# Attention and routing kernel: one projection per head pair with a DMA crossing, next pair's maxima first, denominators from four 32-column parts

## The chip, the cores and the metric

One core of one Trainium2 chip runs the whole program. The metric is device time in microseconds (us) of one launch, as the median of several; smaller is better.

## The reference

The input is x of 16 sequences x 512 tokens x 256 features. After a layer norm, two branches start from the same xn: attention and a routed feed-forward network. The output is x + attention + feed-forward.

```python
h = layer_norm(xn) * ln_scale + ln_bias
c_q, c_kv = h @ w_down_q.T, h @ w_down_kv.T              # 128 latent features each
q, k, v = c_q @ w_up_q.T, c_kv @ w_up_k.T, c_kv @ w_up_v.T   # 16 heads of 64
e, o = q[..., 0::2], q[..., 1::2]                        # the same for k
q = interleave(e * cos - o * sin, e * sin + o * cos)
attn = softmax(q @ k.T / 8);  out = (attn @ v) @ w_out.T + xn
# routing: for each of 8 experts in turn, the 1024 best of the tokens not yet taken
# feed-forward: each expert's 1024 rows through gelu(h @ w1 + b1) @ w2 + b2
```

## The kernel before, in words

The program has three stages. The first (layer norm, routing scores, rounding of the weights) and the last (feed-forward by expert, with indirect DMAs) frame the attention stage, which the change is about. Attention runs over 16 sequences, two in a loop body (even, odd); a sequence runs over 8 pairs of heads (`p`, and `g` counts pairs over all sequences). Every engine has its own instruction stream, in an order written out by hand in its `body`, and semaphores are all that links them.

Data is held transposed: a pair's q and k are tiles of 128 partitions (2 heads x 64 features) x 512 tokens. A float32 value is split into a rounded part and the rest, and products are built from those: a projection is three matmuls (`mm3`, L434). Because the rotation mixes neighbouring features, there are two projections each for q and k, one with plain and one with swapped weight columns ("qA", "qB", "kA", "kB", L471). Each goes to the one shared PSUM bank `xb` (`at_mixed`), VectorE multiplies it by cos or sin into `rot` (`rotate`, L872), and GpSimd adds the halves to `qr` and `kr` (`sum_q`, `sum_k`). ScalarE rounds them into `qC` and `kA`, and copies the rounded q and k a second time so that the scores' correction terms can be stacked over 128 rows (`rounded`, `rounded_k`, L653 to L671). VectorE and GpSimd subtract the rounded from the full value (`k_rest`, `q_rest`).

For every pair there are then:
- four maxima (`maxima` L483 on TensorE, `reduce` L868 on VectorE, 128 x 1024 each) over the one two-bank tile `mb`. They give each query's maximum of its rounded scores. `maxima_rows` turns the eight columns of maxima into rows, and `row_maxima` (L881) writes them, through a diagonal mask `own`, into 8 rows of `qD`, which the score product subtracts.
- four score tiles (`scores` L503) in a ring of two PSUM tiles, `exps` on ScalarE (L673), and `times_v` (L518).
- the denominators: GpSimd adds two pairs of key tiles (`add_half` L1007, into `halves`), TensorE sums each over the partitions with a matrix of ones, 64 columns wide per head (L534), VectorE transposes, inverts, transposes back (`den_rows`, `reciprocals`) and multiplies (`normalise`).

The pipeline is staggered: in the iteration of pair p the scores of p run, the maxima of p+1, the projections of p+2, and the normalisation of p-1. Routing for an expert is spread over the 16 pairs of two sequences as small VectorE operations: `route_first` (L827) and `route_second` (L840) once a pair, and a sum over partitions on TensorE (`total`, L538), which also uses `xb`. The uses of `xb` are numbered in `x_order` (L358), and each waits until the use before it has been read. At p = 4 and 5 the next sequence's rows are transposed and its latents `cl` computed (`transpose_z`, `latents`; `normed`, `latent` on ScalarE; `rest` on GpSimd). After pair 7 come 64 matmuls of the output projection (L557) into `mb`, and then the next sequence's values (`values`, L463).

SP's queue does nothing within a pair: three DMAs a sequence, for the rows read and stored.

## Time and profile before

| | us |
|---|---|
| median of 3 runs (3346.75 to 3351.81) | 3350.7 |
| the profiled execution | 3334.88 |
| its span, first to last instruction | 3333.1 |
| PE busy (matmuls) | 2860.1 (86%) |
| DVE busy | 2280.7 (68%) |
| ACT busy | 1463.4 (44%) |
| POOL busy | 1447.2 (43%) |

PE is TensorE's matmul row and PEld its weight loads; DVE, ACT and POOL are VectorE, ScalarE and GpSimd; SPq is SyncE's queue. Matmuls are pipelined, so one lasts longer than the distance to the next one's start, and the distances are what counts. The granted clock is the share of TensorE's full clock that it was given; mean of the run 0.962. Attention lies from about 195 to 2900 us of the span, as 16 sequences of about 170 us.

### The profile page before, as it was taken

The numbers are of one execution on the slowest core, as the hardware profiler recorded it, in microseconds if no ns is written. First come the engines' busy times: TensorE is split into PE (matmuls) and PEld (weight loads), VectorE is DVE, ScalarE is ACT, GpSimd is POOL, SyncE is SP. The second block draws the span as 40 slices with busy tenths as digits, with TensorE's granted clock in tenths as the row PEclk, the third lists the DMA queues.
The fourth block names the chain that finished last, engine by engine and source line by source line (L and its number), as shares of the span: only waits on it lengthen the run. The fifth ranks groups of instructions, "written<-read, shape, count | busy, mean of one in ns | idle before, by whom it ended". The sixth has DMA issues, their size and how long they took to land. (4 is left out here: it accounts for less than half of the span.)

```text
span 3333.1 us, 40785 instructions
## 1 busy us (share of the span) xinstructions
PE 2860.1 (86%) x12466; PEld 1791.9 (54%) x12466; DVE 2280.7 (68%) x3558; ACT 1463.4 (44%) x1959; POOL 1447.2 (43%) x913
## 2 busy tenths in 40 slices
PE   3578888888888898889888989898889899789998
PEld 1244545454545454545454545454545555478887
DVE  4458685868685858586868586867677666456665
ACT  3445353535444545454544444535354545233332
POOL 2135353435353534343534343444444566544432
PEclk8779999999999999999999999999999999889999
DMA  6300000000000000000000000000000000043331
GB/s 233 139 0 7 13 7 14 7 13 7 14 7 13 7 14 7 13 7 14 7 13 1 21 1 13 7 10 11 7 13 7 13 7 13 16 132 100 126 114 39
DMA packets 77828, 100.81 MB, mean 30 GB/s; under 512 B 16688, under 2 KB 60592, under 8 KB 77360
## 3 DMA queue, kind: packets, MB, share of 16 engines
q1 hardware_dynamic: 67248, 72.97, 6.7%
q0 software_dynamic: 10368, 25.21, 2.4%
q8 instruction: 109, 1.79, 0.2%
q14 instruction: 103, 0.84, 0.1%
HBM read 64.57 MB, written 33.59 MB: 29 GB/s over the span
## 5 line engine op out<-in xcount | busy, mean ns | idle before, releaser
L1012 POOL TENSOR_TENSOR at_halves<-at_probs 128x1024 f32<-128x1024 f32 x256 | 608.1, 2376 | 531.6 <-ACT at_probs L678 438.4
L678 ACT ACTIVATE at_probs<-at_ring 128x1024 f32<-128x1024 f32 x512 | 511.7, 1022 | 628.9 <-PE at_ring L514 628.9
L870 DVE TENSOR_REDUCE at_mx<-at_maxima 128x2 f32<-128x1024 f32 x512 | 618.5, 1208 | 96.8 <-PE at_maxima L496 96.4
L496 PE MATMUL at_maxima<-at_kA,at_qC 128*128 128x512 f32 x1024 | 374.1, 448 | 149.9 <-DVE at_mx L870 121.7
L524 PE MATMUL at_out<-at_probs,at_V 128*64 128x512 f32 x2048 | 490.9, 600 | 0.0
L513 PE MATMUL at_ring<-at_qC,at_kA 128*128 128x512 f32 x1024 | 431.2, 421 | 1.1 <-issue 0.5
L514 PE MATMUL at_ring<-at_qD,at_kB 72*128 72x512 f32 x1024 | 415.3, 406 | 0.0
L991 POOL TENSOR_TENSOR at_qD<-at_qr,at_qC 64x512 fp32r<-64x512 f32 x128 | 184.4, 1440 | 462.4 <-ACT at_kA L665 462.1
L861 DVE TENSOR_TENSOR at_kA<-at_kr,at_kA 64x512 fp32r<-64x512 f32 x256 | 192.9, 754 | 245.7 <-ACT at_kA L665 227.5
L496 PEld LDWEIGHTS at_maxima<-at_kA,at_qC 128*128 128x128 f32 x1024 | 170.7, 197 | 289.2 <-DVE at_mx L870 160.1
L998 POOL TENSOR_TENSOR at_qr<-at_rot 128x512 f32<-128x512 f32 x128 | 164.2, 1283 | 285.1 <-DVE at_rot L878 285.1
L513 PEld LDWEIGHTS at_ring<-at_qC,at_kA 128*128 128x128 f32 x1024 | 200.6, 196 | 145.7 <-issue 97.0
L665 ACT CAST at_kA<-at_kr 64x512 fp32r<-64x512 f32 x256 | 157.9, 617 | 264.7 <-POOL at_kr L1005 262.7
L524 PEld LDWEIGHTS at_out<-at_probs,at_V 128*64 128x64 f32 x2048 | 136.0, 137 | 237.8 <-issue 220.4
L534 PE MATMUL at_mixed<-at_halves,ones 128*64 128x512 f32 x1024 | 241.6, 592 | 0.0
L688 ACT COPY at_V<-at_ring 128x1024 f32<-128x1024 f32 x64 | 64.9, 1014 | 389.5 <-PE at_ring L438 389.5
L557 PE MATMUL at_maxima<-at_wo,at_oT 128*128 128x256 f32 x1024 | 225.3, 381 | 0.0
L514 PEld LDWEIGHTS at_ring<-at_qD,at_kB 72*128 72x128 f32 x1024 | 201.0, 196 | 41.1
L878 DVE TENSOR_TENSOR at_rot<-at_mixed,at_cos 128x512 f32<-128x512 f32 x256 | 176.9, 691 | 58.4 <-PE at_mixed L438 52.7
L557 PEld LDWEIGHTS at_maxima<-at_wo,at_oT 128*128 128x128 f32 x1024 | 193.2, 190 | 38.6 <-issue 13.0
L1234 PE MATMUL ff_ps_o<-ff_w,ff_hh 128*128 128x256 f32 x1536 | 201.6, 283 | 9.1 <-DVE ff_hh L1325 9.1
L1234 PEld LDWEIGHTS ff_ps_o<-ff_w,ff_hh 128*128 128x128 f32 x1536 | 197.5, 188 | 19.8 <-DVE ff_hh L1325 11.4
(165 smaller groups left out, 4739.0 us busy)
## 6 DMA issues: line engine op xcount, KB each, us to landing
rows_scratch<-ln_zb SPq DMA_DIRECT2D x16, 1024.0 KB, 8.6
at_zr<-rows_scratch SPq DMA_DIRECT2D x32, 512.0 KB, 3.4
ff_raw<-in_w SPq DMA_DIRECT2D x16, 1024.0 KB, 8.2
ln_x<-in_x SPq DMA_DIRECT2D x16, 512.0 KB, 3.4
rows_scratch<-at_zr SPq DMA_DIRECT2D x16, 512.0 KB, 3.0
raw_wq<-in_wq SPq DMA_DIRECT2D x1, 1024.0 KB
raw_wk<-in_wk SPq DMA_DIRECT2D x1, 1024.0 KB
at_wo<-in_woT SPq DMA_DIRECT2D x1, 1024.0 KB
```

The source lines that it names most:

```text
L496: last = T.matmul(mb[:, i], qC[:, par, head, q * P:(q + 1) * P], kA[:, par, head], start=True, stop=True)
L513: T.matmul(slot[:, head], kA[:, par, head, keys], qC[:, par, head], start=True, stop=False)
L514: last = T.matmul(slot[:, head], kB[0:DH + MROWS, par, head, keys], qD[0:DH + MROWS, par, head], start=False, stop=True)
L524: last = T.matmul(po[head * DH:(head + 1) * DH], V[:, kt, h * DH:(h + 1) * DH], probs[:, p % 2, kt, head], start=(kt == 0), stop=(kt == TQ ...
L534: last = T.matmul(xb[head * DH:(head + 1) * DH], t["ones"][:, 0:DH], halves[:, half, head], start=(half == 0), stop=(half == 1))
L557: last = T.matmul(mb[:, q // 2, (q % 2) * D:(q % 2 + 1) * D], oT[:, p, q * P:(q + 1) * P], wo[:, p], start=(p == 0 and q % 2 == 0), stop=( ...
L678: A.activation(probs[:, p % 2, kt], ring[ring_local(b, "S", p, kt) % 2][:], ACT.Exp, scale=SCALE).then_inc(ring_read, 1)
L861: V_.tensor_tensor(kA[o, par, head], kr[s], kA[s, par, head].bitcast(F32), ALU.subtract).then_inc(alo_ready, 1)
L870: V_.tensor_reduce(mx[:, 2 * j:2 * j + 2], mb[:], AX.X, ALU.max, negate=True).then_inc(m_read, 1)
L991: G.tensor_tensor(qD[0:DH, p % 2, 0], qr[0:DH], qC[0:DH, p % 2, 0].bitcast(F32), ALU.subtract).then_inc(qlo_ready, 1)
L1012: G.tensor_tensor(halves[:, half], probs[:, p % 2, 2 * half], probs[:, p % 2, 2 * half + 1], ALU.add).then_inc(halves_added, 1)
L1234: last = T.matmul(acc(q), xx, ww, start=(f == 0 and m == 0 and q % 2 == 0), stop=(f == NF - 1 and m == 2), skip_group_check=True)
```

## The change

- q and k are projected once a pair each (`wq`, `wk` lose the swapped half). `rotate` is one VectorE instruction that reads `xb` twice and multiplies it by cos and by sin (`turns`), 128 x 1024. The sin half then crosses to the neighbouring partition with two DMAs from SP (odd to even rows, even to odd), and GpSimd adds it.
- The second copies by ScalarE become two DMAs per head (`stack`). Rounding for pair p+2 comes at the end of pair p instead of at the start of the next iteration.
- The eight rows of maxima are copied by ScalarE (`maxima_copied`) and laid into one row of `qD` by one DMA (`spread_maxima`). `row_maxima` and its mask go; the score product has 65 rows where it had 72.
- TensorE's order in a pair starts with the maxima of the next pair; k is projected before q. The last maxima come just before `times_v`, the sum of routing counts just before the last maxima, after `latents` at p = 5.
- `add_half` goes. Denominators are four parts of 32 columns (head x key-tile parity), summed by a small matmul with the matrix `merge` after the transposition, as a further use of `xb`.
- VectorE's order changes accordingly; the rests of pair p+2's first head come at the end of the pair, the pair's `q_rest` between the last two maxima.

```diff
+            def cross(n, what, g):
+                w, done, summed = (0, q_crossed, qr_ready) if what == "q" else (1, k_crossed, kr_ready)
+                sp.wait_ge(x_read, n + 1)
...
+                sp.dma_start(crossed[0::2, w], rot[1::2, w, 1]).then_inc(done, 16)
+                sp.dma_start(crossed[1::2, w], rot[0::2, w, 1]).then_inc(done, 16)
+            def stack(g, p, head):
...
+                sp.wait_ge(hi_ready, 2 * g + head + 1)
+                sp.sem_inc(reload, 1)
+                sp.dma_start(qC[o, par, head].bitcast(F32), qC[s, par, head].bitcast(F32)).then_inc(q_stacked[head], 16)
+                sp.dma_start(kB[0:DH, par, head].bitcast(F32), kA[s, par, head].bitcast(F32)).then_inc(k_stacked[head], 16)
+            def spread_maxima(g, p):
+                sp.wait_ge(m_copied, g + 1)
...
+                for p in range(PAIRS):
+                    g = PAIRS * b + p
+                    if not last or p + 1 < PAIRS:
+                        stack(g + 1, p + 1, 0)
+                    spread_maxima(g, p)
+                    if not last or p + 1 < PAIRS:
+                        stack(g + 1, p + 1, 1)
+                    if not last or p + 2 < PAIRS:
+                        for what in ("k", "q"):
+                            cross(x_at(xs, (what, p + 2)), what, g + 2)
...
                 if j % 2 == 0:
                     pe.wait_ge(alo_ready, 2 * g + head + 1)
+                    pe.wait_ge(q_stacked[head], 16 * (g + 1))
...
+                for half in range(TQ // 2):
                     for head in range(2):
-                        last = T.matmul(xb[head * DH:(head + 1) * DH], t["ones"][:, 0:DH], halves[:, half, head],
-                                        start=(half == 0), stop=(half == 1))
+                        for j in range(2):
+                            r = 32 * (2 * head + j)
+                            last = T.matmul(xb[r:r + 32], t["ones"][:, 0:32], probs[:, p % 2, 2 * half + j, head],
+                                            start=(half == 0), stop=(half == TQ // 2 - 1))
                 last.then_inc(x_full, 1)
+            def den_merged(xs, p):
+                pe.wait_ge(x_read, x_at(xs, ("sum", p)))
+                T.matmul(xb[:, 0:S // 32], t["merge"][:], rec[:, ::32], start=True, stop=True).then_inc(x_full, 1)
...
+                    mxs(0)
+                    proj("k")
                     scores(b, g, p, 0)
+                    mxs(1)
                     scores(b, g, p, 1)
-                    mxs(0)
-                    proj("qA")
-                    mxs(1)
+                    proj("q")
                     scores(b, g, p, 2)
-                    proj("qB")
                     mxs(2)
+                    if p:
+                        den_merged(xs, p - 1)
                     scores(b, g, p, 3)
...
                     if p == 5 and not last:
                         latents(b + 1, ring_at(b, "c"))
+                    if ("total", p) in X[xs[1]]:
+                        total(xs, i, p)
+                    mxs(3)
+                    for kt in range(TQ - 1):
+                        times_v(b, g, p, kt)
+                    if nxt:
+                        maxima_rows(g + 1)
...
+                    if after:
+                        rounded(g + 2, p + 2, 0, ring_at(b, "S", p, TQ - 1) + 1)
+                    if nxt:
+                        maxima_copied(g + 1)
+                    if after:
+                        rounded(g + 2, p + 2, 1, None)
...
                     if p:
                         den_rows(xs, g - 1, p - 1)
+                    if nxt:
+                        k_rest(g + 1, p + 1, 1)
                     red(0)
-                    turn("qA")
+                    turn("k")
+                    red(1)
+                    turn("q")
                     if p:
                         reciprocals(xs, g - 1, p - 1)
-                    red(1)
-                    if p:
                         normalise(b, last, g - 1, p - 1)
-                    turn("qB")
                     red(2)
-                    turn("kA")
                     if ("total", p) in X[xs[1]]:
                         take_total(xs, p)
+                    if nxt:
+                        q_rest(g + 1, p + 1)
                     red(3)
-                    turn("kB")
-                    if nxt:
-                        row_maxima(g + 1, p + 1)
+                    if ahead:
+                        k_rest(g + 2, p + 2, 0)
```

## Rows read from the trace of the kernel before

**Rows 1.** The page, part 1: busy us (share of the span) and instructions.
```profile
PE 2860.1 (86%) x12466; PEld 1791.9 (54%) x12466; DVE 2280.7 (68%) x3558; ACT 1463.4 (44%) x1959; POOL 1447.2 (43%) x913
```

**Rows 2.** Busy time by stretch: us from:to, length, engines busy, PEclk, DMA share, GB/s.
```profile
892.00:898.40 6.40, 4.75 (x11) 3.20 (x11) 4.34 (x5) 3.98 (x6) 2.67 (x2) 0.50 0.00 0
944.94:962.67 17.73, 15.28 (x65) 8.32 (x63) 15.74 (x25) 8.95 (x13) 8.55 (x5) 1.00 0.00 0
981.40:1002.84 21.44, 18.52 (x78) 10.50 (x76) 15.60 (x25) 11.27 (x16) 11.91 (x7) 1.00 0.01 2
2618.35:2634.91 16.56, 15.22 (x62) 8.12 (x61) 12.56 (x17) 8.96 (x13) 12.30 (x9) 1.00 0.01 1
```

**Rows 3.** Timeline of PE: start us, us, line, shapes, count, idle before and its releaser.
```profile
891.23 0.73 PE L496 MATMUL at_maxima<-at_kA,at_qC 128*128 128x512 f32 x2 [1.43 <-DVE at_kA L861]
...
955.86 0.38 PE L544 MATMUL at_mixed<-at_rt_cnt,ones 128*128 128x7 f32 x2 [0.86 <-DVE at_rot L878]
...
956.65 0.39 PE L436 MATMUL at_mixed<-at_cl,at_wk 128*128 128x512 f32 x1
956.88 0.39 PE L437 MATMUL at_mixed<-at_cl,at_wk 128*128 128x512 f32 x1
...
958.33 2.80 PE L524 MATMUL at_out<-at_probs,at_V 128*64 128x512 f32 x12
960.96 1.89 PE L534 MATMUL at_mixed<-at_halves,ones 128*64 128x512 f32 x8
962.67 1.03 PE L524 MATMUL at_out<-at_probs,at_V 128*64 128x512 f32 x4
```

**Rows 4.** Timeline of DVE, in the same pair and the two after it.
```profile
956.28 0.17 DVE L732 COPY at_rt_tot<-at_mixed 128x7 f32<-128x7 f32 x1 [0.55 <-PE at_mixed L544]
956.85 1.23 DVE L870 TENSOR_REDUCE at_mx<-at_maxima 128x2 f32<-128x1024 f32 x1 [0.40 <-PE at_maxima L496]
...
958.70 1.22 DVE L884 TENSOR_TENSOR at_qD<-at_maxima,at_own 8x1024 fp32r<-8x1024 f32 x1
...
960.79 1.70 DVE L763 TENSOR_TENSOR at_rt_ge<-at_rt_v,at_rt_cand 128x448 f32<-128x448 f32 x1
...
967.54 0.69 DVE L878 TENSOR_TENSOR at_rot<-at_mixed,at_cos 128x512 f32<-128x512 f32 x1
...
978.53 0.63 DVE L763 TENSOR_TENSOR at_rt_ge<-at_rt_v,at_rt_cand 128x448 f32<-128x448 f32 x1
```

**Rows 5.** Timeline of POOL: the rest of q's first head, at two places.
```profile
890.53 1.78 POOL L991 TENSOR_TENSOR at_qD<-at_qr,at_qC 64x512 fp32r<-64x512 f32 x1 [26.41 <-ACT at_kA L665]
...
960.74 1.26 POOL L991 TENSOR_TENSOR at_qD<-at_qr,at_qC 64x512 fp32r<-64x512 f32 x1 [0.73 <-ACT at_kA L665]
```

**Rows 6.** Groups by line: count | busy us, mean ns | idle before and its releasers.
```profile
L1012 POOL TENSOR_TENSOR at_halves<-at_probs 128x1024 f32<-128x1024 f32 x256 | 608.1, 2376 | 531.6 <-ACT at_probs L678 438.4 <-PE at_mixed L438 92.6
...
L1005 POOL TENSOR_TENSOR at_kr<-at_rot 128x512 f32<-128x512 f32 x128 | 162.6, 1270 | 92.9 <-DVE at_rot L878 92.9
...
L665 ACT CAST at_kA<-at_kr 64x512 fp32r<-64x512 f32 x256 | 157.9, 617 | 264.7 <-POOL at_kr L1005 262.7
...
L986 POOL TENSOR_TENSOR at_cl<-at_h,at_cl 128x1024 fp32r<-128x1024 f32 x16 | 37.8, 2364 | 60.0 <-ACT at_cl L651 60.0
```

**Rows 7.** DMA issues: transfer, queue, count, KB each, median us from issue to landing.
```profile
at_zr<-rows_scratch SPq DMA_DIRECT2D x32, 512.0 KB, 3.4
...
ff_b<-in_b SPq DMA_DIRECT2D x8, 128.0 KB, 4.2
...
ident<-in_ident SPq DMA_DIRECT2D x1, 64.0 KB, 1.8
```

**Rows 8.** Timeline of SP's queue, the second of a row of DMAs.
```profile
1.19 0.42 SPq L1410 DMA_DIRECT2D before<-in_before  x1
```

**Rows 9.** Timeline of PE: where the output projections of two sequences running start.
```profile
867.54 14.08 PE L557 MATMUL at_maxima<-at_wo,at_oT 128*128 128x256 f32 x64
...
1039.40 14.08 PE L557 MATMUL at_maxima<-at_wo,at_oT 128*128 128x256 f32 x64
```

More of the change, by code:

```diff
@@ L380, in x_uses @@
         def x_uses(i, odd, last):
[L382 removed]
+            before = 4 + (X_EVEN + X_ODD) * i + ((X_EVEN_LAST if last else X_EVEN) if odd else 0)
             return before, ("odd" if odd else "even") + ("_last" if last else "")
@@ L426, in _ @@
             sp.sem_inc(res_stored, STORED0)
+            for p in range(2):
+                for j, what in enumerate(("k", "q")):
+                    cross(2 * p + j, what, p)
+                if p == 0:
+                    for head in range(2):
+                        stack(0, 0, head)
             each_pair(sp, body)
@@ L601, in body @@
                             earlier(xs, i, j)
-                    for kt in range(TQ - 1):
-                        times_v(b, g, p, kt)
-                    denominators(b, xs, g, p)
+                    denominators(b, xs, p)
                     times_v(b, g, p, TQ - 1)
                 g = PAIRS * b + PAIRS - 1
-                pe.wait_ge(m_rows, g + 1 if last else g + 2)
+                pe.wait_ge(m_copied, g + 1 if last else g + 2)
                 for p in range(PAIRS):
+                    if p == 3:
+                        den_merged(xs, PAIRS - 1)
                     out_pair(b, p)
@@ L615, in _ @@
             for p in range(2):
-                for j, what in enumerate(("qA", "qB", "kA", "kB")):
-                    project(4 * p + j if p + j else None, what, p, 0)
+                for j, what in enumerate(("k", "q")):
+                    project(2 * p + j if p + j else None, what, p, 0)
             for j in range(4):
@@ L651, in latent, with maxima_copied @@
                 A.copy(cl[:, 0], h32[:]).then_inc(chi_ready, 1)
+            def maxima_copied(g):
+                act.wait_ge(mt_full, g + 1)
+                if not (isinstance(g, int) and g == 0):
+                    act.wait_ge(m_rows, 16 * g)
+                A.copy(mrows[:], mb[0:MROWS, 0, 0:P]).then_inc(m_copied, 1)
             def rounded(g, p, head, ring_done):
                 par, s = p % 2, slice(head * DH, (head + 1) * DH)
-                o = slice((1 - head) * DH, (2 - head) * DH)
                 if head == 0:
@@ L661, in rounded @@
                 A.copy(qC[s, par, head], qr[s])
-                A.copy(qC[o, par, head], qr[s])
                 if head == 0:
@@ L665, in rounded @@
                 A.copy(kA[s, par, head], kr[s]).then_inc(hi_ready, 1)
-            def rounded_k(p):
-                par = p % 2
-                for head in range(2):
-                    last = A.copy(kB[0:DH, par, head], kr[head * DH:(head + 1) * DH])
-                last.then_inc(kb_ready, 1)
             def exps(b, g, p, kt):
@@ L691, in body @@
                     nxt = not last or p + 1 < PAIRS
-                    done = ring_at(b, "V") if p == 0 else ring_at(b, "S", p - 1, TQ - 1) + 1
-                    if nxt:
-                        rounded(g + 1, p + 1, 0, done)
-                        rounded(g + 1, p + 1, 1, None)
-                        rounded_k(p + 1)
+                    after = not last or p + 2 < PAIRS
                     exps(b, g, p, 0)
@@ L976, in _ @@
                 reduce(0, j)
-            row_maxima(0, 0)
+            k_rest(1, 1, 0)
             each_pair(dve, body)
```

178 lines of the change are left out of this document (84 added, 94 removed).

## The prediction, made before the changed kernel ran

> **What bounds the kernel now.** I read the page's busy shares first: PE is busy 86% of the span, no other engine near it [rows 1]. Then the busy time by stretch, for one pair in steady state: it lasts 17.73 us, with PE busy 15.28 and DVE busy 15.74 [rows 2]. So inside a pair neither engine is full and both are nearly so. The timelines show why: the two alternate. The maxima tile `mb` and the bank `xb` are single, so a matmul waits for the last VectorE read and the next read waits for that matmul: PE stands still 0.86 us for a rotation [rows 3], DVE 0.55 us for the counts and 0.40 us for the maxima [rows 4]. A pair without routing takes 16.56 us with DVE busy 12.56 and PE still 15.22 [rows 2]: taking 3.2 us from DVE alone gave 1.2. The change takes from both. A whole routed sequence takes 1039.40 - 867.54 = 171.9 us [rows 9]; the pair of p = 5 takes 21.44 [rows 2], as latents are made there.
>
> **TensorE, part by part.** Removed: six projection matmuls, 0.23 apart (956.65 to 956.88) [rows 3]: 1.4 us. Added: the merge, a two-instruction matmul of 16 columns, about what the routing sum's two instructions cost, 0.24. The denominators keep 64-column instructions' work but in 32-column pieces: before, 8 instructions in 962.67 - 960.96 = 1.71 us [rows 3], two heads side by side, so 0.43 for each if it were alone. After, 16 instructions in four parts side by side: 16 x 0.43 / 4 = 1.71, no change. No row shows four at once; if they only overlap in twos it is 3.4, if not at all 6.9. I take 1.71, as the two-part row shows full overlap and the weights to load are half as wide; 3.4 stays in the range. PE is then busy 15.28 - 1.4 + 0.2 = 14.1 us a pair by the same view (about 13 in start-to-start distances).
>
> The Trainium skill (TensorEngine Tiling (Array Packing), Key Properties) has a rule against this part: changing the tiling mode drains the engine. By the rows, passing from `times_v`'s last group (962.67) to 128-column scores costs at most 0.1 us, and two such passages more would lie in a stretch where PE runs ahead of DVE (below), so the sum doesn't change; if they lay on the path at 0.3 us a pair, the result would be some 38 us later.
>
> **VectorE.** Removed: `row_maxima`, 1.22 [rows 4]; four rotations of 0.69 [rows 4] become two of 128 x 1024 out of PSUM, for which the nearest rows (1.22 for the 8 x 1024 product, 1.23 for the reduction) give 1.22: 2.76 to 2.44, 0.32 less. One more thing is in the 15.74: the comparison of routing takes 1.70 when GpSimd's `q_rest` starts just before it (960.74 against 960.79) and 0.63 when not [rows 4, 5]. Where DVE starts first, GpSimd is the one that waits (1.78 instead of 1.26) [rows 5]. So two-input SBUF operations of the two don't run together, and who is first wins. DVE without such collisions: 15.74 - 1.22 - 0.32 - 1.07 = 13.1 us.
>
> What DVE waits for in the new order, laid out by these durations: (1) After the rotation of q it wants the merge, which comes only behind that rotation: 0.6, as the routing count showed (0.55) [rows 4]. (2) `q_rest` comes about 4.5 us after the start of q's rotation, while GpSimd's `sum_q` (1.27 [rows 6]) is running: +0.75. (3) `k_rest` of the first head meets GpSimd's `q_rest`, released by the same semaphore but while DVE is still in the last reduction: +0.8. (4) Gaps between dependent routing steps, 0.2. Together 13.1 + 0.6 + 0.75 + 0.8 + 0.2 = **15.5 us a routed pair**, against 17.73. PE follows with room: after the start of the last maxima (0.47) come `times_v` (2.63), the row transposition (0.2), the denominators (1.71) and the last `times_v` (0.95), 5.9 us [rows 3], and the next pair's first maxima are only needed about 7.9 us after, so 2 us of PE are free; another gap of about 1.8 us is left before the last maxima. The routing counts at their new place take 0.24 of that gap, so cost nothing. If the cover goes they cost 0.24.
>
> **ScalarE and GpSimd.** ScalarE loses four copies of 0.62 [rows 6] and gains one of 8 x 128, under 0.4; GpSimd loses two additions of 2.38 [rows 6]. Neither is on the path; their worth is that the rounding can follow at once.
>
> **The DMA path.** SP issues nine DMAs a pair, 0.46 apart (0.42 each plus the gap) [rows 8], 4.1 us of issuing in 15.5. A landing is 1.8 us for 64 KB and 3.4 for 512 KB [rows 7]; these are 128 KB, between SBUF and SBUF, which no row shows, so 1.3 to 4.2 (the 128 KB row, queued behind others) are the ends and I take 2.05, nearest to the 64 KB row. The loop: rotation of q 1.22, SP wakes 0.2, second crossing 0.46, landing 2.05, to GpSimd 0.25, sum 1.27, two roundings 1.25: `hi_ready` 6.7 us after the rotation began. DVE comes to `k_rest` at 7.15, so 0.4 is spare. Then the stacking, 2.2, to 8.9; the first maxima need it at 11.3, 2.4 spare. The row of maxima is copied right after its transposition and lands some 1.2 us before the first scores. By the Trainium skill (DMA: Bandwidth & Descriptors, Anatomy of one DMA) a fixed 2.0 us plus the bytes at 436 GB/s would be 2.3 for 128 KB, an estimate; the spare 0.4 takes that in, and the sum stays.
>
> Queued behind SP's waits: at the end of a sequence SP waits for `out_done` before it stores, and the next sequence's stacking and maxima row stand behind the store. The values' 6 us cover them, with about 1 us left.
>
> **One new stall.** The new sequence's latents reach `proj("k")` at p = 6. On ScalarE, `latent` now stands behind the roundings and the copy of the maxima: it starts about 4.9 us after the last maxima of p = 5, two copies take 2.1, GpSimd's rest 2.36 [rows 6]: ready at 9.4, wanted at 6.4, with scores and all else of PE behind it. After what DVE has spare this is +2.7 us. Latents before the last maxima add 1.05 at p = 5 (2.8 in a gap of 1.8). Pair 1 gets +0.7, as pair 0 is short (7.2 from first to last maxima) and its DMA loop isn't.
>
> **The sum.** From last maxima to last maxima: pair 0 with the output projection (14.1 [rows 9]) and the values (24 matmuls at 0.23 and short waits, 6): 5.9 + 14.1 + 6 + 7.2 = 33.2; pairs 1 to 7: 7 x 15.5 + 0.7 + 1.05 + 2.7 = 113; together 146.1. PE's clock fell to 0.50 for 6.4 us behind a gap of 1.43 at the sequence's start [rows 2, 3]; that gap goes, but the stall of p = 6 is longer, so I add 2.5: 148.6, against 171.9: 23.3 less. The unrouted pairs of the last two sequences go from 16.56 to about 13.5 (13.1 less routing's 2.2 is under PE's 13, plus waits), 7 x 3 = 21 a sequence. In all 14 x 23.3 + 2 x 21 = 368. Stages one and the start: half the weights of q and k to split, rotations fewer, DMA waits more: 5 less. Span 3333.1 - 373 = 2960, execution 2962. The median shown stands 15.8 us above the profiled execution, so **2978 us**, 11% faster.
>
> **Rivals.**
> (a) No collisions: DVE's rests miss GpSimd's additions. Speaks for it that small shifts decide who is first [rows 5]; against, that (3) is released by one event. 14.9 a pair (the DMA loop and the merge then hold), 0.6 x 7.5 x 16 = 72 less: 2906.
> (b) The four parts overlap only in twos: PE +1.7, of which the 2 us of room takes part, and later waits add up to 1.15 a pair: 128 x 1.15 = 147: 3125. The two-part row speaks against it [rows 3].
> (c) The clock. Each pair has a gap of about 1.8 us where before a steady pair had none over 0.9; behind one of 1.43 a stretch ran at the lower level [rows 2, 3]. If each pair has such a stretch, with 4.75 busy in 6.4, PE loses 2.4 to 3 and has 2 spare: 1 us a pair, 3106. Against it: PE is busy nearly as much as before.
> (d) Landings of 4.2 us: stacking ends 8.85 + 0.15 + 4.2 = 13.2 instead of 11.3: +1.9 for 7 pairs, 16 times: 213, so 3190. The page's 128 KB row [rows 7] speaks for it, the 64 KB and 512 KB rows against.
> (e) Slower than before: the same loop, crossing plus stacking through one in-order SP queue, becomes the bound. It takes two landings a pair; all the gain is gone at 18.8 us a pair, which is a landing of 4.9 us. At 6 us: +5.5 x 112 = 616, 3590. The 3.4 us of the 512 KB row speaks against it [rows 7].
> (f) It doesn't do what it says: what is removed was hidden. Then 3350; PE and DVE both lose work in every pair, so hardly.
>
> **How the numbers follow.** Forecast 0.52 (2930 to 3040), (a) 0.12, (b) 0.10, (c) 0.13, (d) 0.07, (e) 0.04, (f) 0.02. The range reaches from (a) to (b) with a margin, 2890 to 3145. A difference within 0.2% is no change that a measurement can tell. Faster 0.94, same 0.01, slower 0.05.
>
> **What would show it.** Steady pairs of 15.5 us with DVE busy over 90%; L763 back at 0.63 and `q_rest` of DVE near 1.4; a PE gap of about 1.8 us before the last maxima, released by DVE's reduction; 16 denominator instructions in 1.7 us; crossings that land in about 2 us; a PE gap of about 3 us at p = 6 released by GpSimd's rest of `cl`. I am wrong if maxima wait for a DMA, if the denominators take over 2.5 us, or if steady pairs show a clock under 0.9.

## The result and the profile after

The changed kernel takes 3249.8 us (median of 4 runs, 3245.5 to 3254.7) against 3351.3 for the kernel before beside it: ratio 0.971, 95% interval 0.969 to 0.974. It is 3% faster; 11% was forecast, and the time lies above the forecast's range of 2890 to 3145 us. Its profiled execution took 3254.68, span 3252.8.

The page's part 1, against [rows 1]:

```profile
PE 2807.8 (86%) x12978; PEld 1713.7 (53%) x12978; DVE 2105.6 (65%) x3174; ACT 1174.9 (36%) x1575; POOL 871.4 (27%) x657
```

The work went as planned: DVE lost 175 us and POOL 576. PE lost only 52, though six projection matmuls a pair at 0.23 us are 177 us less: the `times_v` matmuls, unchanged in number, went from 490.9 us busy (L524 before) to 624.9 (L575). Where that comes from stands in the stretches, against [rows 2]: first two neighbouring steady pairs, then the first 6.6 us of the second and what follows them, then two routed sequences, then the last two intervals from one output projection to the next.

```profile
1011.58:1028.69 17.11, 14.26 (x68) 7.35 (x68) 14.13 (x22) 7.32 (x10) 4.69 (x4) 0.98 0.35 106
1028.69:1047.00 18.31, 16.82 (x67) 8.15 (x67) 13.81 (x21) 6.63 (x9) 4.31 (x3) 0.83 0.20 58
1028.60:1035.20 6.60, 6.51 (x15) 1.83 (x15) 4.96 (x12) 1.14 (x2) 3.02 (x2) 0.52 0.17 40
1035.20:1048.00 12.80, 11.00 (x57) 6.66 (x56) 9.92 (x13) 5.50 (x7) 1.29 (x1) 1.00 0.20 62
...
984.58:1145.01 160.43, 145.96 (x648) 82.29 (x647) 112.15 (x165) 61.67 (x81) 38.85 (x26) 0.93 0.22 63
1145.01:1308.80 163.79, 145.97 (x647) 83.29 (x645) 115.42 (x175) 61.65 (x81) 38.62 (x26) 0.93 0.22 62
2442.12:2625.61 183.49, 150.76 (x635) 85.94 (x633) 96.97 (x114) 61.16 (x81) 66.45 (x55) 0.87 0.29 55
2625.61:2810.96 185.35, 143.61 (x589) 80.29 (x587) 83.88 (x93) 52.12 (x67) 59.57 (x54) 0.86 0.19 43
```

With nearly the same instructions, PE is busy 14.26 us in one pair and 16.82 in the next, and the difference is the clock: 0.52 over 6.6 us, 1.00 behind them. A stretch at the lower clock is called cold from here on. A sequence takes 160.4 or 163.8 us, in turn, at a mean clock of 0.93, where 148.6 was forecast. Before, they took in turn 169.4 and some 172 us, not 171.9 each as the forecast read from [rows 9]:

```profile
1039.40:1208.80 169.40, 149.91 (x616) 88.53 (x614) 124.21 (x189) 79.64 (x105) 74.55 (x42) 0.98 0.03 10
1208.80:1380.96 172.16, 149.53 (x614) 87.68 (x612) 125.67 (x199) 79.62 (x105) 74.67 (x42) 0.98 0.03 10
```

The last two intervals (161.2 and 149.6 us in the trace before) are 183.5 and 185.4: there the change costs 58 us. The timeline of PE shows where the clock falls, and the last row, of DVE, what waits for it:

```profile
1011.58 0.73 PE L546 MATMUL at_maxima<-at_kA,at_qC 128*128 128x512 f32 x2 [0.26 <-DVE at_mx L933]
1012.24 2.79 PE L575 MATMUL at_out<-at_probs,at_V 128*64 128x512 f32 x12
1014.97 0.27 PE L551 MATMUL at_maxima<-ident,at_mx 128*8 128x128 f32 x1
1015.17 1.92 PE L587 MATMUL at_mixed<-at_probs,ones 128*32 128x512 f32 x16
1017.03 1.08 PE L575 MATMUL at_out<-at_probs,at_V 128*64 128x512 f32 x4
...
1028.69 1.22 PE L546 MATMUL at_maxima<-at_kA,at_qC 128*128 128x512 f32 x2 [1.81 <-DVE at_mx L933]
1029.84 5.34 PE L575 MATMUL at_out<-at_probs,at_V 128*64 128x512 f32 x12
...
1047.30 0.73 PE L546 MATMUL at_maxima<-at_kA,at_qC 128*128 128x512 f32 x2 [1.80 <-DVE at_mx L933]
...
1064.58 0.73 PE L546 MATMUL at_maxima<-at_kA,at_qC 128*128 128x512 f32 x2 [1.80 <-DVE at_mx L933]
...
1082.19 0.73 PE L546 MATMUL at_maxima<-at_kA,at_qC 128*128 128x512 f32 x2 [0.93 <-DVE at_mx L933]
1082.85 2.79 PE L575 MATMUL at_out<-at_probs,at_V 128*64 128x512 f32 x12
...
1037.30 0.72 DVE L948 STREAM_TRANSPOSE at_rec<-at_mixed 128x512 f32<-128x512 f32 x1 [1.91 <-PE at_mixed L587]
```

The forecast gap of 1.8 us ahead of the last maxima is there, and behind it the clock is at its lower level (1.2 GHz) for the twelve `times_v` matmuls: 5.34 or, in the two pairs that follow, 4.49 us instead of 2.79. This is so in five of a sequence's eight pairs (p = 1, 2, 3, 6 and 7); at p = 4 (1082.19) the gap is 0.93 and they take 2.79. The sixteen denominator instructions take 1.92 for the 1.89 of eight before [rows 3], so four 32-column parts do run side by side.

By the distance from one transposition of the maxima to the next, the iterations take (sequence from 985 us on): p = 0 33.5, p = 1 20.1, p = 2 and 3 17.3, p = 4 15.9, p = 5 17.4, p = 6 21.7, p = 7 17.2, and p = 0 of the next, even, sequence 37.8. (The transposition stands behind `times_v`, so p = 4 looks short only because its own `times_v` ran at full speed, 1.7 us less than those of p = 3; from last maxima to last maxima, 1064.58 to 1082.19, that iteration takes 17.6.) The transfers (page part 6, against [rows 7]) land as forecast:

```profile
at_crossed<-at_rot SPq DMA_DIRECT2D x512, 128.0 KB, 2.0
at_qC<-at_qC SPq DMA_DIRECT2D x256, 128.0 KB, 2.2
at_kB<-at_kA SPq DMA_DIRECT2D x256, 128.0 KB, 2.4
```

### The profile page after: what moved, and what is told of

It reads as the page before. It is cut to its first block and busy times, and to the rows that moved or that the text cites. A ratio compares the mean times of both kernels' runs of the same rounds, so it can differ in the third digit from the quotient of the medians.

```text
span 3252.8 us, 43436 instructions
## 1 busy us (share of the span) xinstructions
PE 2807.8 (86%) x12978; PEld 1713.7 (53%) x12978; DVE 2105.6 (65%) x3174; ACT 1174.9 (36%) x1575; POOL 871.4 (27%) x657
## 5 line engine op out<-in xcount | busy, mean ns | idle before, releaser
L575 PE MATMUL at_out<-at_probs,at_V 128*64 128x512 f32 x2048 | 624.9, 742 | 0.8 <-DVE at_oT L961 0.8
L1056 POOL TENSOR_TENSOR at_kr<-at_rot,at_crossed 128x512 f32<-128x512 f32 x128 | 164.2, 1283 | 1308.1 <-DMA at_crossed<-at_rot 1308.1
L565 PE MATMUL at_ring<-at_qD,at_kB 65*128 65x512 f32 x1024 | 423.6, 414 | 0.0
L575 PEld LDWEIGHTS at_out<-at_probs,at_V 128*64 128x64 f32 x2048 | 153.3, 166 | 396.4 <-issue 388.2
L940 DVE TENSOR_TENSOR at_rot<-at_mixed,at_turns 128x1024 f32<-128x1024 f32 x256 | 313.5, 1225 | 56.8 <-PE at_mixed L487 42.7
L924 DVE TENSOR_TENSOR at_kA<-at_kr,at_kA 64x512 fp32r<-64x512 f32 x256 | 204.8, 800 | 195.3 <-ACT at_kA L730 187.8
L727 ACT CAST at_qC<-at_qr 64x512 fp32r<-64x512 f32 x256 | 157.7, 616 | 417.3 <-POOL at_qr L1050 414.2
L1050 POOL TENSOR_TENSOR at_qr<-at_rot,at_crossed 128x512 f32<-128x512 f32 x128 | 162.0, 1266 | 346.2 <-DVE at_qD L929 295.3
L587 PE MATMUL at_mixed<-at_probs,ones 128*32 128x512 f32 x2048 | 246.2, 598 | 9.2 <-DVE at_rt_work L857 9.2
L1043 POOL TENSOR_TENSOR at_qD<-at_qr,at_qC 64x512 fp32r<-64x512 f32 x128 | 212.1, 1657 | 107.7 <-ACT at_kA L730 107.5
L565 PEld LDWEIGHTS at_ring<-at_qD,at_kB 65*128 65x128 f32 x1024 | 207.7, 203 | 43.4
L615 PEld LDWEIGHTS at_maxima<-at_wo,at_oT 128*128 128x128 f32 x1024 | 192.0, 190 | 37.8 <-issue 13.0
L948 DVE STREAM_TRANSPOSE at_rec<-at_mixed 128x512 f32<-128x512 f32 x128 | 91.8, 717 | 136.9 <-PE at_mixed L587 124.7
```

Source lines behind the costliest of these rows:

```text
L565: last = T.matmul(slot[:, head], kB[0:DH + 1, par, head, keys], qD[0:DH + 1, par, head], start=False, stop=True)
L575: last = T.matmul(po[head * DH:(head + 1) * DH], V[:, kt, h * DH:(h + 1) * DH], probs[:, p % 2, kt, head], start=(kt == 0), stop=(kt == TQ ...
L587: last = T.matmul(xb[r:r + 32], t["ones"][:, 0:32], probs[:, p % 2, 2 * half + j, head], start=(half == 0), stop=(half == TQ // 2 - 1))
L615: last = T.matmul(mb[:, q // 2, (q % 2) * D:(q % 2 + 1) * D], oT[:, p, q * P:(q + 1) * P], wo[:, p], start=(p == 0 and q % 2 == 0), stop=( ...
L924: V_.tensor_tensor(kA[o, par, head], kr[s], kA[s, par, head].bitcast(F32), ALU.subtract).then_inc(alo_ready, 1)
L940: V_.tensor_tensor(rot[:, 0 if what == "q" else 1], xb[:].unsqueeze(1).broadcast_to([P, 2, S]), turns[:], ALU.mult).then_inc(x_read, 1)
```

## The experiments

Three theories were on the table: the clock (rival (c), priced too low), a loop over several engines that the forecast's sum lacks, and, for the last two sequences, GpSimd's indirect scatters of the routing order (`scatter_order`, 64 in all, four or five a pair). The kernel before ran beside each; its ratio stands behind each time.

**Filling the gap.**

```diff
+                    pe.wait_ge(o_done, g + O0)
+                    for _ in range(6):
+                        T.matmul(po[:], wk[:, 0, 0:P], wk[:, 0, 0:S], start=True, stop=True)
                     mxs(3)
```

> The changed kernel with one addition: six matmuls of 128x512 by constants are put into the 1.80 us gap ahead of the last two maxima matmuls of every pair (they write the output bank, which the first probabilities-times-values matmul starts anew, so nothing that is computed changes). Theory 1, the clock: the gap is what takes the granted clock to 0.5 for the stretch behind it, where twelve value matmuls took 4.49 or 5.34 us against 2.79 at full clock. Six matmuls at 0.23 us are 1.4 us, so they fit into the gap and cost nothing themselves; the pairs p = 2, 3 and 7, 17.2 us now, should take 15.5 to 15.9 as p = 4 does, the pair p = 6 some 2 us less than its 21.7, and a sequence 6 to 9 us less than 160.4 and 163.8: 3140 us for the kernel (3110 to 3175). Theory 2, the clock falls for another reason (what TensorE does over the whole pair) or the cold stretch lies beside a wait: cold time and pair period stay as they are, within 3240 to 3260 us. Theory 3, what is put in delays the maxima, because they stand in TensorE's order ahead of them: 0.2 to 0.5 us more a pair, 3270 to 3310.

3205.6 us (0.958, 0.955 to 0.961), 44 us less, though every instruction of the kernel is still there and 768 more. 3110 to 3175 was expected if the clock alone held the pairs, so the time missed that range. A steady pair, a whole sequence and the filled gap:

```profile
1015.90:1032.60 16.70, 15.66 (x76) 8.47 (x74) 14.04 (x22) 6.63 (x9) 4.31 (x4) 1.00 0.23 64
...
968.11:1123.17 155.06, 146.66 (x696) 87.58 (x694) 112.01 (x165) 61.66 (x81) 38.78 (x26) 1.00 0.23 65
```
```profile
1027.80 1.66 PE L656 MATMUL at_out<-at_wk 128*128 128x512 f32 x6 [0.68 <-DVE at_oT L964]
```

The clock stays at full speed, so theory 1 holds for the gap. But the pairs went to 16.7 us, not to 15.5. The expectation had taken the 15.9 of p = 4 for a pair at full clock, but that pair is short only by the way it is measured. At full clock something else holds a pair at 16.7.

**Useful work in the gap.** `times_v` for kt = 0 and 1 ahead of `mxs(3)`, except at p = 5:

```diff
+                    early = 0 if p == 5 and not last else 2
+                    for kt in range(early):
+                        times_v(b, g, p, kt)
                     mxs(3)
-                    for kt in range(TQ - 1):
+                    for kt in range(early, TQ - 1):
```

> The changed kernel with one move and nothing added: the first two key tiles' probabilities-times-values (4 matmuls of 512 columns, some 0.9 us at full clock) are issued ahead of the last two maxima matmuls instead of behind them, in every pair but p = 5 of a sequence. Theory 1, the clock and the order: they run in the 1.80 us gap, which shrinks to 0.9 us or less, and 0.9 us leave TensorE's stretch behind the maxima; if the shorter gap also keeps the clock, the cold pairs gain 1.7 + up to 0.9 us, 14.8 to 15.6 us a pair: 3110 us (3060 to 3170). If the clock still falls, only 0.9 us a pair or nothing is gained (the VectorE order behind the last maxima sets the pair then): 3170 to 3250. Theory 2, the gap is not the cause and VectorE's or the transfers' chain sets the pair: no change, 3240 to 3260.

3179.2 us (0.949, 0.947 to 0.952), 71 less. The clock is back (1.00 over two steady pairs), but the time misses the 3060 to 3170 expected for that, as the pair is again 16.7 us. Its timeline shows the chain that holds it:

```profile
1002.66 1.27 POOL L1053 TENSOR_TENSOR at_qr<-at_rot,at_crossed 128x512 f32<-128x512 f32 x1 [1.20 <-DVE at_qD L932]
...
1003.97 0.62 ACT L730 CAST at_qC<-at_qr 64x512 fp32r<-64x512 f32 x1 [3.07 <-POOL at_qr L1053]
1004.49 0.62 ACT L733 CAST at_kA<-at_kr 64x512 fp32r<-64x512 f32 x1
...
1005.14 0.69 DVE L927 TENSOR_TENSOR at_kA<-at_kr,at_kA 64x512 fp32r<-64x512 f32 x1 [0.66 <-ACT at_kA L733]
...
1018.50 0.69 DVE L932 TENSOR_TENSOR at_qD<-at_qr,at_qC 64x512 fp32r<-64x512 f32 x1
...
1019.35 1.27 POOL L1053 TENSOR_TENSOR at_qr<-at_rot,at_crossed 128x512 f32<-128x512 f32 x1 [2.52 <-DVE at_qD L932]
```

GpSimd's `sum_q` overwrites `qr`, so it waits until VectorE's `q_rest` has read it. It releases ScalarE's roundings, they release VectorE's `k_rest`, and all of VectorE's pair lies between that and the next `q_rest`: 1019.35 - 1002.66 = 16.69 us round.

**Shortening the loop.** On the kernel with two key tiles moved, `q_rest` goes ahead of the reciprocals:

```diff
                     turn("q")
+                    if nxt:
+                        q_rest(g + 1, p + 1)
                     if p:
                         reciprocals(xs, g - 1, p - 1)
...
-                    if nxt:
-                        q_rest(g + 1, p + 1)
                     red(3)
```

> The kernel with two key tiles' value products moved into the gap (3179.2 us), and one VectorE instruction moved in it: the q remainder of head 1 goes ahead of the reciprocals instead of behind the third reduction. Theory 1, a loop over three engines bounds a pair once the clock is back: VectorE's q remainder releases GpSimd's q sum, that releases ScalarE's roundings, those release VectorE's k remainder, all in order; GpSimd stood 2.52 us waiting for that remainder and VectorE 0.66 us for the rounding. With it earlier the q sum starts when its crossing lands, about 1.3 us sooner, and the pair falls from 16.7 us to 15.7 to 16.2; kernel 3120 us (3090 to 3150). Theory 2, VectorE's own work bounds the pair and the order inside it is worth nothing: 16.6 to 16.8 us a pair, 3170 to 3190.

3118.7 us (0.931, 0.928 to 0.935), 60 us less by moving one instruction, and pairs of 15.8 us: theory 1. `sum_q` now waits for its crossing:

```profile
999.83 1.27 POOL L1053 TENSOR_TENSOR at_qr<-at_rot,at_crossed 128x512 f32<-128x512 f32 x1 [0.93 <-DMA at_crossed<-at_rot]
...
1012.90 0.69 DVE L932 TENSOR_TENSOR at_qD<-at_qr,at_qC 64x512 fp32r<-64x512 f32 x1
...
1015.66 1.27 POOL L1053 TENSOR_TENSOR at_qr<-at_rot,at_crossed 128x512 f32<-128x512 f32 x1 [0.93 <-DMA at_crossed<-at_rot]
```

**The same move without the other.** The identical edit on the changed kernel, gap and all:

> The changed kernel with VectorE's q remainder ahead of the reciprocals and nothing else, so the gap ahead of the last maxima stays. Theory 1, two bounds lie one behind the other: the clock's cold stretch (17.2 us a pair) hides the loop over VectorE, GpSimd and ScalarE (16.7), so freeing the loop alone gives little: pairs p = 2, 3 and 7 stay at 16.9 to 17.3, a sequence gains 0 to 3 us: 3235 us (3210 to 3255). Theory 2, the loop was the bound and the clock a bystander: pairs of 15.7 to 16.2, 3160 to 3190 us. Theory 3: the remainder now delays the third reduction by 0.7 us and lengthens the gap: 17.5 to 18 a pair, 3260 to 3310.

3275.9 us (0.980, 0.978 to 0.983): 26 slower than the changed kernel, where the same edit was worth 60 in the one above. The steady pairs stay cold, at 17.4 us. Its timeline, PE and then DVE a pair before:

```profile
1057.38 0.73 PE L546 MATMUL at_maxima<-at_kA,at_qC 128*128 128x512 f32 x2 [1.94 <-DVE at_mx L933]
1058.04 4.49 PE L575 MATMUL at_out<-at_probs,at_V 128*64 128x512 f32 x12
...
1041.99 1.54 DVE L924 TENSOR_TENSOR at_kA<-at_kr,at_kA 64x512 fp32r<-64x512 f32 x1
...
1047.25 0.72 DVE L948 STREAM_TRANSPOSE at_rec<-at_mixed 128x512 f32<-128x512 f32 x1 [1.56 <-PE at_mixed L587]
```

The gap is 0.13 longer, DVE now waits 1.56 us for denominators that the cold `times_v` delays, and `k_rest` takes 1.54 instead of 0.69 because it starts while GpSimd's `q_rest` runs (1041.73, for 1.26). So the two bounds lie one behind the other, as theory 1 says: with the loop freed, the cold stretch still holds the pair. The 3210 to 3255 expected with it was missed, and the loss in the median isn't explained in full: the profiled execution (3259.8, the fastest of the four) is 5 us slower than the changed kernel's, with the last two intervals 16 us longer (200.2 and 184.9) and all the rest 11 us shorter.

**The scatters.** First all 64 behind the last pair:

```diff
-                    if last_two:
-                        k = PAIRS * odd + p
-                        scatter_order(range(NT * (k - 1) // (2 * PAIRS - 1), NT * k // (2 * PAIRS - 1)) if k else ())
...
             each_pair(pool, body)
+            scatter_order(range(NT))
```

> The changed kernel with the 64 indirect scatters of the routing order (on GpSimd, four in each pair of the last two sequences) all moved behind the last pair. Theory 1, contention: the last two sequences took 183.5 and 185.4 us against 160.4 and 163.8 because the scatters lengthen the landings of the maxima row and of the crossings (and hold GpSimd). Without them each takes 150 to 163 us, 20 to 30 less; the landing of the maxima row in them falls from some 8 us to 1.8 to 2.2. The scatters then take 70 to 90 us by themselves ahead of the experts' stage, so the kernel as a whole takes 3250 to 3300 us. Theory 2, it is the missing routing counts and the clock that make these sequences slow: they stay at 175 to 186 us each, and the kernel takes 3320 to 3340.

3239.6 us (0.967, 0.964 to 0.970). The last two intervals fall to 156.5 and 161.3 us, 51 us less together. Landings between 2460 and 2640 us, of the changed kernel and then of this one:

```profile
at_crossed<-at_rot SPq DMA_DIRECT2D x32, 128.0 KB, 2.8
at_qC<-at_qC SPq DMA_DIRECT2D x15, 128.0 KB, 4.9
at_kB<-at_kA SPq DMA_DIRECT2D x15, 128.0 KB, 3.7
```
```profile
at_crossed<-at_rot SPq DMA_DIRECT2D x40, 128.0 KB, 2.0
at_qC<-at_qC SPq DMA_DIRECT2D x20, 128.0 KB, 2.2
at_kB<-at_kA SPq DMA_DIRECT2D x20, 128.0 KB, 2.4
```

In the changed kernel PE waits 17.5 us for `at_qC` in that stretch, here not at all. Theory 1, with a total a little under the one expected, for the price at the end is 36 us more idle ahead of the experts (55.2 against 19.3). There the timeline shows the scatters by themselves, on POOL, and then SP's first transfer behind them:

```profile
2714.12 1.22 POOL L1063 DMA_INDIRECT order_scratch<-token_ids,at_rt_ge  x1 [0.19 <-issue]
...
2794.36 0.96 POOL L1063 DMA_INDIRECT order_scratch<-token_ids,at_rt_ge  x1 [0.31 <-issue]
...
2816.34 0.39 SPq L1167 DMA_DIRECT2D ff_idx<-order_scratch  x1
```

They are issued every 1.27 us, but the first transfer of the experts' stage, which cannot begin before all have landed, goes out at 2816.3, 22 us after the last issue. Over all of them that is (2816.3 - 2714.1) / 64 = 1.6 us each, the number that two expectations below use. It isn't the time that one scatter takes the DMA engines: in the two later runs with scatters at the end the same wait is 20.3 us behind 64 of them (2561.61 to 2581.86) and 17.8 behind 36 (2583.40 to 2601.16), and in its last 15 us the DMA engines are busy 0.00 to 0.01 of the time in all three. What passes in it stays open.

**Is it GpSimd's order or the DMA engines?** The scatters moved ahead of `sum_k`, where GpSimd is idle:

```diff
                         q_rest(g + 1, p + 1)
+                    if last_two:
+                        k = PAIRS * odd + p
+                        scatter_order(range(NT * (k - 1) // (2 * PAIRS - 1), NT * k // (2 * PAIRS - 1)) if k else ())
                     if ahead:
                         sum_k(g + 2)
```

> The changed kernel with the same 64 scatters in the same pairs, but in GpSimd's order behind its q remainder, ahead of its k sum, where it waits some 8.8 us for a crossing, instead of behind its q sum. Theory 1, GpSimd's order: four or five scatters of 1.26 us stand between the q sum and the q remainder that the first scores of the next pair wait for; behind the remainder they delay nothing: the last two sequences fall from 183.5 and 185.4 us to 155 to 168 each, and the kernel to 3205 us (3195 to 3220). Theory 2, contention on the DMA engines: the small descriptors lengthen whatever transfer is in flight, wherever they stand: the landings of the maxima row stay over 4 us, the two sequences stay above 175 us, the kernel within 3235 to 3255.

3257.7 us (0.974, 0.970 to 0.977), intervals of 196.0 and 173.7 us: no gain in sum, so it isn't GpSimd's order. Both numbers lie just outside what theory 2 gave (above 175 us each, at most 3255).

**A combined version.** `times_v(0)` alone in the gap, `q_rest` early, `route_second` (in it `route_take`) between the third and the fourth reduction, scatters as just shown, `stack` and `spread_maxima` for the next sequence ahead of the store, `latent` ahead of `maxima_copied`, and at p = 6 `proj("k")` behind `mxs(1)`. Its core on VectorE:

```diff
+                    mid = not last_two and 1 <= PAIRS * odd + p <= ROUNDS
+                    if mid:
+                        route_second(i, xs, last_two, PAIRS * odd + p)
                     red(3)
```

> A version made from what the runs before showed, six moves and nothing left out: one key tile's value product ahead of the last maxima; VectorE's q remainder ahead of the reciprocals and the routing's taking of a count between the third and the fourth reduction; scatters behind the q remainder on GpSimd; the next sequence's three stackings and the maxima row issued ahead of SyncE's store and of the loop's jump; the latents' rounding on ScalarE ahead of the maxima copy; in pair p = 6 the k projection behind the second maxima. If each holds: a pair 15.5 to 15.9 us (16.7 with the two key tiles alone), the even sequences' first pair 2.5 us less, the last two sequences 150 to 160 us: 3045 us (3010 to 3090). If the loops give each other's gains back: 3120 to 3170.

3060.9 us (0.915, 0.912 to 0.917). Pairs of 15.2 us, and a time within the 3010 to 3090 expected; but the last two intervals are 194.9 and 173.5 where 150 to 160 was expected, and p = 6 of the odd sequences is 20.4 to 22.4 us (18.1 to 19.8 in the kernel it builds on), since routing's lists stand ahead of `den_rows` and the first reduction there and now hold `proj("k")` too. Here one gap did not bring the clock down:

```profile
1045.59 1.08 PE L582 MATMUL at_out<-at_probs,at_V 128*64 128x512 f32 x4 [2.02 <-DVE at_oT L974]
```

Its clock is 1.00 in the 10 us from 1045 to 1055; a cold stretch had ended some 5 us before it.

**Waiting for quiet queues.** From here on p = 6 is changed in even sequences alone, and:

```diff
+                        if k:
+                            pool.wait_ge(m_rows, 16 * (g + 1))
+                            if nxt:
+                                pool.wait_ge(q_stacked[1], 16 * (g + 2))
+                                pool.wait_ge(k_stacked[1], 16 * (g + 2))
+                        scatter_order(range(NT * (k - 1) // (2 * PAIRS - 1), NT * k // (2 * PAIRS - 1)) if k else ())
```

> The combined version (3060.9 us) with two things different: in the even sequences alone the k projection of pair p = 6 stands behind the second maxima (the odd ones, 20.6 us there against 18.1 before, go back), and in the last two sequences GpSimd waits, ahead of its four or five scatters, for the landing of the maxima row and of head 1's stacking, so that no transfer of SyncE is in flight when they start. Theory 1, contention: the scatters' small writes hold the DMA engines (with all of them at the end, 64 issued in 81 us were done in some 102, 1.6 us each), and delay whatever is in flight with them; behind the landings four of them have some 6 us until the next crossing has to land: the last two sequences fall from 194.9 and 173.5 to 155 to 168 us each, with 15 to 20 us from p = 6: 2990 us (2965 to 3025). Theory 2, their 1.6 us each are paid wherever they stand within a pair: 6 to 7 us a pair remain, sequences of 175 to 195: 3035 to 3060.

3068.3 us (0.917, 0.916 to 0.919): theory 2 and worse, 214.5 and 178.8 us. What is issued next pays: crossings land in 5.2 us (median between 2460 and 2640 us) instead of 2.0.

**The best version: all scatters at the end.**

> The same version with all 64 scatters behind GpSimd's last q remainder (no wait of its own). The last two sequences should take 146 to 152 us each, some 70 us less than in the combined version, and the experts' stage start some 40 to 50 us later than the last store (41 in the run with all scatters at the end): with the 15 to 20 us of p = 6 3015 us (2995 to 3040). If the cause of the long last sequences were not the scatters, they would stay at 173 to 195 and the kernel come to 3090 to 3110.

**3006.9 us (0.900, 0.898 to 0.902)**, 10% faster than the kernel before and some 7% faster than the changed one. Two routed sequences and the last two intervals:

```profile
913.73:1059.75 146.02, 136.90 (x649) 78.17 (x647) 112.80 (x165) 61.38 (x81) 37.27 (x26) 1.00 0.24 69
1059.75:1205.51 145.76, 136.57 (x647) 78.08 (x645) 116.30 (x175) 61.47 (x81) 36.30 (x26) 1.00 0.24 70
2234.28:2376.23 141.95, 134.31 (x634) 76.33 (x633) 99.73 (x114) 61.47 (x81) 37.40 (x26) 1.00 0.25 72
2376.23:2522.79 146.56, 126.88 (x590) 70.43 (x588) 83.24 (x92) 52.02 (x67) 57.39 (x51) 0.95 0.19 53
```

**Two scatters a pair, the rest at the end.**

> The best version so far (3006.9 us, all 64 scatters at the end, 142 and 146.6 us for the last two sequences, TensorE 59.2 us idle before the experts' stage), with two scatters a pair put back behind the landings of the maxima row and of the stacking, 30 in all, and 34 left at the end. Theory 1, a delay counts only above the slack: two scatters hold the DMA engines 3.2 us at the 1.6 us each that the run with all at the end gave, the next crossing is issued some 3 us after they start, and the transfers have 2 to 4 us to spare; so the sequences stay under 150 us each and the end is 30 x 1.6 = 48 us shorter: 2965 us (2950 to 2985). Theory 2, each scatter delays a pair by its 1.6 us, slack or not (four or five cost 6 to 13 us a pair): 48 us are won at the end and 40 to 70 lost in the pairs: 3000 to 3030.

3023.4 us (0.904, 0.902 to 0.906), 16 slower. The intervals grow to 161.9 and 151.9 (25 more for 30 scatters, crossings land in 4.7 us); the idle time ahead of the experts shrinks only from 59.2 to 50.3. The expected 48 us at the end were wrong: with all at the end they start at 2481.6, 57 us before attention's last store (2538.7), and that part of them costs nothing; the experts' first index load goes out 43 us behind that store, and here 35 (2566.1 to 2601.2). What 30 scatters fewer can save there is at most their issuing, 1.27 us each, since the wait behind the last one is still there (17.8 us for 20.3).

**The store ahead of the stacking.** On the changed kernel, SyncE alone (`stacks` is the two `stack` and the `spread_maxima` of the next p = 0):

```diff
+                if not last:
+                    stacks(PAIRS * b + PAIRS, 0, True)
                 sp.wait_ge(out_done, b + 1 + OUT0)
                 sp.dma_start(t["rows_by_seq"][b][:, :, D:2 * D], zr[:]).then_inc(res_stored, 16)
```

> The changed kernel with one move on SyncE: the next sequence's first stacking transfers and maxima row are issued ahead of the store of the residual rows and of the loop's jump, instead of behind both. Theory 1: in the even sequences TensorE stood 2.57 us ahead of the first maxima for a transfer that SyncE issued 4.7 us behind its store; issued earlier it has landed long before, and the iteration p = 0 falls from 37.9 to 35.3 us in seven sequences, with the cold stretch behind it perhaps 1.7 us more: 3225 us (3210 to 3240). Theory 2: another wait ends there last (VectorE's residual sum, its own jump of 1.85 us): less than 0.5 us each, 3245 to 3255.

3228.2 us (0.964, 0.961 to 0.968), 22 less: p = 0 of the even sequences goes from 37.8 to 33.3, pair 1 behind it is 1.3 longer (21.3 for 20.0), so that a loop body of two sequences is 3.3 shorter. The timeline of the changed kernel, SP and then PE:

```profile
1160.70 0.41 SPq L465 DMA_DIRECT2D rows_scratch<-at_zr  x1
1165.36 0.51 SPq L431 DMA_DIRECT2D at_qC<-at_qC  x1
...
1167.62 0.82 PE L546 MATMUL at_maxima<-at_kA,at_qC 128*128 128x512 f32 x2 [2.57 <-DMA at_qC<-at_qC]
```

At the odd sequence, whose start is not at the loop's jump, the same two issues lie 1000.27 to 1001.50 = 1.2 us apart, here 4.7.

**Latents first.** ScalarE's `latent` ahead of `rounded` and `maxima_copied` at p = 5:

> The changed kernel with one reordering on ScalarE: in the pair p = 5 of a sequence the copy and rounding of the next sequence's latents come ahead of the roundings of q and k and of the copy of the maxima instead of behind them. Theory 1: TensorE waits in pair p = 6 for these latents (21.7 us against the 17.2 of its neighbours); they come some 2 to 3 us earlier, the pair p = 6 falls to 18 to 20 us, p = 5 stays or grows by up to 1 us: 1.5 to 3 us a sequence, 3215 us (3195 to 3240). Theory 2: the roundings that are now behind them come later by the same time and hold the maxima of pair p = 6, so what p = 6 gains p = 5 loses: 3245 to 3265.

3247.7 us (0.971, 0.967 to 0.974): by the time nothing, as theory 2 said, but not for its reason. In the trace p = 6 falls from 21.7 to 20.4 or 21.1 and a loop body of two sequences by 3.3 us, but the last two intervals grow to 190.9 and 181.1. PE's wait for the latents was only 1.79 us; what makes p = 6 long besides is the cold stretch behind that wait and the one behind its gap; with the gap filled (3205.6 us) it takes 18.8.

## Why the prediction was wrong, step by step

- **TensorE's parts**: right. PE is busy 14.26 us in a pair at full clock (14.1 forecast); rival (b) is out. By the Trainium skill (TensorEngine Tiling (Array Packing), Key Properties) the change of tiling mode drains the engine; no price of it shows here: the sixteen start 0.20 us behind the transposition's start (1014.97 to 1015.17), and the next group 1.86 after them (1017.03), 0.12 for each matmul.
- **VectorE's parts**: the comparison is back at 0.62 (0.63 said), the wait for the merge is 0.49 (0.6 said). The collisions (2) and (3) did not come as foreseen. (2) can't: GpSimd's `sum_q` waits until VectorE's `q_rest` has run (295.3 us in all), so the two are never under way together, and `q_rest` takes 0.69 in the median, not 1.4. In (3) VectorE's `k_rest` starts first and takes 0.69; it is GpSimd's `q_rest` that takes 1.76 in the median, where 1.26 is its time alone [rows 5]. VectorE pays in a routing step of 128 x 1 beside it (L837, 0.67 at 1016.56 where 0.16 was), and `k_rest` stands waiting for ScalarE's rounding before it starts (187.8 us in all), for which the forecast had 0.4 to spare.
- **The loop: the failing step of the 15.5.** "To GpSimd 0.25, sum 1.27 ... `hi_ready` 6.7 us after the rotation began ... 0.4 is spare" left out that `sum_q` also waits for VectorE's `q_rest`, which stands behind the reciprocals, `normalise` and the third reduction. In the kernel with two key tiles moved head 0's roundings end at 1021.8, 8.0 us after q's rotation began (1013.82). The loop is 16.7 us a pair, 1.2 over the forecast. Rivals (d) and (e) looked at the landing in that loop, which was right: 2.0 to 2.4 for 2.05. By the Trainium skill (DMA: Bandwidth & Descriptors, Anatomy of one DMA) 2.3 was the estimate, from a fit to transfers that GpSimd issues; these are SyncE's, and the trace agrees where no scatters are near (2.0 to 2.4), not beside them (up to 4.9).
- **The clock: rival (c), mis-sized.** "+2.5" a sequence was taken, and +1 us a pair for (c), against it that "PE is busy nearly as much as before". Measured: in five pairs a sequence a gap of 1.8 to 1.9 is followed by a cold stretch (0.52), and its `times_v` take 1.7 to 2.6 us more. Part of that comes onto the path, where VectorE's transposition waits for the denominators behind them: 1.91 us at 1037.30, 0.56 a pair later (1054.58), nothing in the third. The room that the forecast gave PE takes up the rest. So a steady pair is 17.3 us, the loop's 16.7 and 0.6 of the clock; at full clock the loop is left, and filling the gap gives 44 us, and not what 1.7 for each of five cold pairs a sequence would be (1.7 x 5 x 16 = 136).
- **The start of a sequence**: "the values' 6 us cover them, with about 1 us left" failed at the loop's jump, where SyncE takes 3.4 us longer: 2.57 us of waiting in every second sequence, and 3.3 us a loop body in all.
- **p = 1 and p = 6**: 20.1 for 16.2 and 21.7 for 18.2. The stall of latents was there with 1.79 us; the cold stretches behind it and behind the gap ahead of the last maxima were not priced.
- **The last two sequences**: "7 x 3 = 21 a sequence" less, 42 together, became 58 more. This is rivals (d) and (e)'s mechanism, landings of 4.9 us (stacking, median), in sixteen pairs alone. Its cause, the scatters beside SyncE's new transfers, was in the trace before and in no rival.
- **The sum's own base**: it took 171.9 us before for every routed sequence, from one pair of rows, while each second one took 169.4. With 148.6 after, the saving was counted 1.3 us a sequence too high.

Together, for the 13 intervals between output projections of routed sequences: 162.0 instead of 148.6 are 174 us, the base 17, the last two 100, the start and the end 1 in sum. That is 292 of the 293 by which the span misses the forecast 2960. The forecast's 148.6 could be had: the best version's 146 us a sequence has the same work in another order.

## What to carry to other kernels

For every in-order engine in a new chain, list all that its instruction waits for, the wait until its target may be overwritten too, and walk the loop once round; each engine's sum of work says nothing on that. A wait of TensorE in every period is priced with what the clock then does to the matmuls behind it, and the cheapest cure is work that is there anyway. When transfers come onto the path, look through the whole trace for other DMA traffic, not only in the steady stretch.

## What the runs showed of the hardware

- A gap of 1.8 to 1.9 us in every pair was followed by a stretch at the lower clock in five pairs of eight; behind gaps of 0.66 (two key tiles moved), 0.93 (p = 4 of the changed kernel) and 1.06 to 1.17 us (p = 4 and one p = 0 of the kernel with `q_rest` alone moved) it stayed at full speed, and once behind 2.02 (1045.59 in the combined version), so the length of a gap alone doesn't settle it. With the gap down to 0.68 by six more matmuls the kernel became 44 us faster: more work on the busiest engine.
- A scatter of one column of 128 indices takes GpSimd 1.27 us to issue, and from the last issue until the next stage's first transfer 17.8 to 22.0 us pass, for 36 as for 64. They lengthen other transfers beside them (2.2 to 4.9 us). They were not cheaper at any place tried inside a pair. Whether it is the size of their writes or the number of descriptors wasn't tried.
- A loop's jump costs SyncE's queue 3.4 us (4.66 against 1.23 between the same two issues; what the second one waits for had been done for over 15 us in both cases).
- One `k_rest` of 64 x 512 takes 0.69 alone and 1.54 beside GpSimd's `q_rest`; the forecast's collision is real, but who meets whom changes with an edit elsewhere.
